# Second attention of a two-layer decoder: one score tile in fourteen exponentiated by VectorE, seven score banks

### Which function is being tuned?

```python
N_HEADS, DIM_HEAD = 16, 8
q = (x @ wq + bq).reshape(B, Sq, H, D).transpose(0, 2, 1, 3)
k = (y @ wk + bk).reshape(B, -1, H, D).transpose(0, 2, 1, 3)
v = (y @ wv + bv).reshape(B, -1, H, D).transpose(0, 2, 1, 3)
scores = jnp.einsum('bhqd,bhkd->bhqk', q, k) / jnp.sqrt(jnp.asarray(D, x.dtype))
attn = jax.nn.softmax(scores, axis=-1)
out = jnp.einsum('bhqk,bhkd->bhqd', attn, v)
out = out.transpose(0, 2, 1, 3).reshape(B, Sq, E)
return out @ wo + bo
```

### What was edited?

Score banks 0 to 6 now form one set of four and one of three, used in turn; bank 7 alone holds the sums. In every fourth unit the fourth bank takes the scores of one tile from further on in the order, which VectorE reads from the bank (clipped and scaled to powers of two) and exponentiates in float32 over SBUF: rounding, a polynomial of degree five in the rest, and a power of two made from integer bits. Two such side tiles go through the steps together, while the reads of the next two are placed between the steps. ScalarE exponentiates 4, 3, 3 and 3 tiles in four units; the sums of a group that holds a side tile wait for VectorE's result. The drain of a pass is one copy of 128 x 512, placed between VectorE's steps by a reckoned schedule; the sums of the next pass wait for it. The order of a unit's scores alternates even and odd heads.

```diff
     with ExitStack() as b8:
-        NSLOT, NBANK = 12, 3
-        ex1 = sb(b8, "ex1", [P, NSLOT, TB])
         NPASS = NQ * NB
         NTILE = 4 * FULL1 + 1
-        NU = NTILE // NBANK
-        assert NTILE % NBANK == 0 and NSLOT % NBANK == 0
...
+        TOTAL = NPASS * NTILE
+        FOUR, THREE = 4, 3
+        RUN = FOUR + THREE
+        NSLOT = 2 * RUN
+        PERIOD = 2 * RUN
+        AHEAD = 50
+        def place(tile):
             w, n = divmod(tile, NTILE)
-            return w * NG + min(n // 4, FULL1)
-        def bank(w, n):
-            return (w * NTILE + n) % (2 * NBANK)
-        def slot(w, n):
-            return (w * NTILE + n) % NSLOT
+            return w, min(n // 4, FULL1), n % 4
+        side_at = {}
+        tile, unit = AHEAD, 2
+        while tile < TOTAL - 1:
+            w, g, j = place(tile)
+            if g == FULL1:
+                tile -= 1
+                w, g, j = place(tile)
+            side_at[unit] = tile
+            tile, unit = tile + PERIOD, unit + 4
+        SIDE = [side_at[u] for u in sorted(side_at)]
+        SIDE_UNIT = sorted(side_at)
+        SIDE_OF = {tile: i for i, tile in enumerate(SIDE)}
+        NSIDE = len(SIDE)
+        assert NSIDE % 2 == 0
+        UNITS, unit, tile = [], 0, 0
+        while tile < TOTAL:
+            size = (THREE if unit % 2 else FOUR) - (unit in side_at)
+            held = []
+            while len(held) < size and tile < TOTAL:
+                if tile not in SIDE_OF:
+                    held.append(tile)
+                tile += 1
+            UNITS.append(held)
+            unit += 1
+        NU = len(UNITS)
+        assert SIDE_UNIT[-1] < NU
+        UNIT_OF = {tile: u for u, held in enumerate(UNITS) for tile in held}
+        SPOT_OF = {tile: k for held in UNITS for k, tile in enumerate(held)}
+        def base_bank(u):
+            return FOUR if u % 2 else 0
+        def base_slot(u):
+            return RUN * (u // 2 % 2) + base_bank(u)
+        def sum_of(tile):
+            w, g, j = place(tile)
+            return w * NG + g
+        def tiles_of(w, g):
+            first = w * NTILE + 4 * g
+            return [first] if g == FULL1 else [first + j for j in range(4)]
+        NSUM = NPASS * NG
+        LAST_UNIT = []
+        for v in range(NSUM):
+            units = [UNIT_OF[tile] for tile in tiles_of(*divmod(v, NG)) if tile in UNIT_OF]
+            LAST_UNIT.append(max(units + LAST_UNIT[-1:]))
+        SUMS_BEHIND = [[v for v in range(NSUM) if LAST_UNIT[v] + 2 == u] for u in range(NU + 2)]
+        UNIT_TIME = list(itertools.accumulate([len(held) + 0.25 for held in UNITS], initial=0.0))
+        def drained(w):
+            return UNIT_TIME[min(LAST_UNIT[(w + 1) * NG - 1] + 2, NU)] + 2.3
+        CHAIN = ("round", "early", "part", "power", "first", "second", "late", "third", "fourth", "last")
+        LASTS = (1.4, 1.4, 2.65, 1.4, 2.65, 2.65, 1.4, 2.65, 2.65, 2.65)
+        DRAIN_AT, now, w = {}, 0.0, 0
+        for p in range(NSIDE // 2):
+            for k, step in enumerate(CHAIN):
+                i = 2 * p + 2 if step == "early" else 2 * p + 3
+                if step in ("early", "late") and i < NSIDE:
+                    now = max(now, UNIT_TIME[SIDE_UNIT[i]])
+                if p == 0 and k == 0:
+                    now = max(now, UNIT_TIME[SIDE_UNIT[1]] + 1.4)
+                behind = all(i // 2 < p for tile, i in SIDE_OF.items() if tile < (w + 1) * NTILE)
+                if w < NPASS and behind and now + LASTS[k] / 2 >= drained(w):
+                    DRAIN_AT[p, step] = w
+                    now = max(now, drained(w)) + 1.7
+                    w += 1
+                now += LASTS[k]
+        DRAINED = w
...
+        ex1 = sb(b8, "ex1", [P, NSLOT, TB])
+        exs = sb(b8, "exs", [P, 2, 2, TB])
+        part = sb(b8, "part", [P, 2, 2, TB])
+        whole_ = sb(b8, "whole_", [P, 2, TB])
+        power = sb(b8, "power", [P, 2, TB], I32)
...
-            @block.gpsimd
-            def _(pool):
-                PL.memset(o1[:, :, :], 0.0).then_inc(S("o1_zero"), 1)
...
-                    if w * NU + u >= 2:
-                        pe.wait_ge(S("exped1"), w * NU + u - 1)
+                def scores(u):
+                    if u >= 2:
+                        pe.wait_ge(S("exped1"), u - 1)
+                    if u >= 2 and u - 2 in side_at:
+                        pe.wait_ge(S("side_read"), SIDE_OF[side_at[u - 2]] + 1)
+                    spots = [(tile, base_bank(u) + k) for k, tile in enumerate(UNITS[u])]
+                    if u in side_at:
+                        spots.append((side_at[u], FOUR - 1))
+                    rows = [[x for x in spots if place(x[0])[2] % 2 == a and place(x[0])[1] < FULL1] for a in range(2)]
+                    left = [x for x in spots if place(x[0])[1] == FULL1]
+                    if len(rows[1]) > len(rows[0]):
+                        rows.reverse()
+                    order = left + [x for pair in itertools.zip_longest(*rows) for x in pair if x is not None]
+                    for tile, b in order:
+                        last = score(tile, b)
                     last.then_inc(S("scored1"), 1)
-                def values(w, g):
+                def values(v):
...
+                    w, g = divmod(v, NG)
                     quad = w // NB
+                    for tile in tiles_of(w, g):
+                        if tile in SIDE_OF:
+                            pe.wait_ge(S("side_done"), SIDE_OF[tile] // 2 + 1)
                     if g == 0:
                         if quad >= 2 and w % NB == 0:
                             pe.wait_ge(S(f"v1_in{quad % 2}"), 16 * VIN * (quad // 2))
-                        if w >= 2:
-                            pe.wait_ge(S("o1_read"), 4 * (w - 1))
+                        if w >= 1:
+                            pe.wait_ge(S("o1_read"), w)
+                        else:
+                            pe.wait_ge(S("sums_zero"), 1)
                     for j in range(4):
-                        out = ps[32 * j:32 * j + VW, 6 + w % 2, :]
...
-                            last = M.matmul(out, V1[:, quad % 2, g, VW * j:VW * j + VW], ex1[:, slot(w, 4 * g + j), :],
+                            tile = w * NTILE + 4 * g + j
+                            if tile in SIDE_OF:
+                                i = SIDE_OF[tile]
+                                moving = exs[:, i // 2 % 2, i % 2, :]
+                            else:
+                                moving = ex1[:, base_slot(UNIT_OF[tile]) + SPOT_OF[tile], :]
...
-                for w in range(NPASS):
-                    for u in range(NU):
-                        scores(w, u)
-                        for g in range(NG):
-                            if w and ready_at(g) == NU + u:
-                                values(w - 1, g)
-                        for g in range(NG):
-                            if ready_at(g) == u:
-                                values(w, g)
-                for g in range(NG):
-                    if ready_at(g) >= NU:
-                        pe.wait_ge(S("exped1"), (NPASS - 1) * NU + ready_at(g) - 1)
-                        values(NPASS - 1, g)
+                for u in range(NU):
+                    scores(u)
+                    for v in SUMS_BEHIND[u]:
+                        values(v)
+                for u in range(NU, NU + 2):
+                    for v in SUMS_BEHIND[u]:
+                        pe.wait_ge(S("exped1"), u - 1)
+                        values(v)
             def _(act):
-                for w in range(NPASS):
-                    for u in range(NU):
-                        act.wait_ge(S("scored1"), w * NU + u + 1)
-                        over = w * NTILE + NBANK * u + NBANK - 1 - NSLOT
-                        if over >= 0:
-                            act.wait_ge(S("summed1"), group_of(over) + 1)
-                        s, b = slot(w, NBANK * u), bank(w, NBANK * u)
-                        C.activation(ex1[:, s:s + NBANK, :], ps[:, b:b + NBANK, :], ACT.Exp)\
-                            .then_inc(S("exped1"), 1)
+                for u in range(NU):
+                    act.wait_ge(S("scored1"), u + 1)
+                    if u >= 4:
+                        act.wait_ge(S("summed1"), sum_of(UNITS[u - 4][-1]) + 1)
+                    s, b, n = base_slot(u), base_bank(u), len(UNITS[u])
+                    C.activation(ex1[:, s:s + n, :], ps[:, b:b + n, :], ACT.Exp)\
+                        .then_inc(S("exped1"), 1)
             @block.vector
             def _(dve):
-                dve.wait_ge(S("o1_zero"), 1)
-                for w in range(NPASS):
+                def take(i):
+                    dve.wait_ge(S("scored1"), SIDE_UNIT[i] + 1)
+                    if i >= 4:
+                        dve.wait_ge(S("parted"), i // 2 - 1)
+                    V.tensor_scalar(part[:, i // 2 % 2, i % 2, :], ps[:, FOUR - 1, :], LOWEST_X, LOG2E, ALU.max, ALU.mult)\
+                        .then_inc(S("side_read"), 1)
```

(101 more changed lines are left out.)

### Where does the old version spend its time?

One profiled execution on the slowest core, in us unless ns is written; L12 is line 12 of the kernel. 1 busy time (PEld: TensorE's weight loads), 2 busy tenths in 40 slices (PEclk: granted clock), 3 DMA queues, 4 the chain that ended last, 5 costly groups with the idle time before them and its releaser, 6 DMA issues. The chain is left out here.

```text
span 1843.2 us, 22701 instructions
## 1 busy us (share of the span) xinstructions
PE 1566.4 (85%) x8229; PEld 601.5 (33%) x8229; DVE 857.6 (47%) x2331; ACT 1373.5 (75%) x1441; POOL 156.9 (9%) x154
## 2 busy tenths in 40 slices
PE   5689788898988984594789999999999999995896
PEld 3464244554554553543211111111111111112342
DVE  7677999999999998565220000000000000003334
ACT  5736778887887875312279999999999999993432
POOL 3640111111102011010000000000000000000000
PEclk8769899999999997697669999999999999998998
DMA  4340869869679698360000003200310000003200
GB/s 118 119 129 0 159 142 206 180 155 228 149 162 218 152 205 211 87 167 27 5 18 1 1 1 44 33 1 1 50 27 1 1 1 1 1 1 98 92 1 12
DMA packets 70414, 147.59 MB, mean 80 GB/s; under 512 B 22121, under 2 KB 40770, under 8 KB 69370
## 3 DMA queue, kind: packets, MB, share of 16 engines
q0 software_dynamic: 13616, 75.73, 20.6%
q1 hardware_dynamic: 56250, 69.50, 13.9%
q10 hardware_dynamic: 432, 0.85, 0.1%
HBM read 56.82 MB, written 14.02 MB: 38 GB/s over the span
## 5 line engine op out<-in xcount | busy, mean ns | idle before, releaser
L1937 ACT ACTIVATE ex<-ps 128x1536 f32<-128x1536 f32 x536 | 721.9, 1493 | 6.0 <-PE ps L1891 5.9
L1906 PE MATMUL ps<-ex,V 128*9 128x512 f32 x3200 | 419.8, 597 | 0.5 <-ACT ex L1937 0.4
L851 PE MATMUL ps<-K,qst 128*128 128x512 f32 (+1 forms) x832 | 393.6, 604 | 31.3 <-ACT srow L921 22.1
L1891 PE MATMUL ps<-Q,K 52*128 52x512 bf16 (+1 forms) x1632 | 322.7, 385 | 39.1 <-ACT ex L1937 34.2
L1947 DVE COPY o<-ps 9x512 f32<-9x512 f32 x32 | 22.0, 687 | 714.2 <-PE ps L1910 713.5
L1052 DVE MAX8 cand<-srow 128x8 f32<-128x200 f32 (+1 forms) x1024 | 318.3, 358 | 9.0 <-ACT srow L921 8.9
L1012 DVE SCALAR_TENSOR_TENSOR both<-srow,top,both 128x1536 f32<-128x1536 f32 (+1 forms) x128 | 239.3, 1870 | 24.6 <-ACT both L938 24.2
L921 ACT COPY srow<-ps 128x1024 f32<-128x1024 f32 (+1 forms) x224 | 205.0, 924 | 47.4 <-PE ps L851 46.4
L938 ACT ACTIVATE both<-srow,shift 128x1536 f32<-128x1536 f32 (+1 forms) x128 | 209.4, 1638 | 22.5 <-DMA both<-both 20.9
L1891 PEld LDWEIGHTS ps<-Q,K 52*128 52x128 bf16 (+1 forms) x1632 | 60.7, 94 | 448.2 <-ACT ex L1937 433.2
L851 PEld LDWEIGHTS ps<-K,qst 128*128 128x128 f32 x832 | 150.8, 198 | 168.0 <-issue 116.4
(11 more groups left out here) (331 smaller groups left out, 1056.5 us busy)
## 6 DMA issues: line engine op xcount, KB each, us to landing
both<-both POOLq DMA_DIRECT2D x69, 768.0 KB, 8.7
v_ring<-v_rows SPq DMA_DIRECT2D x84, 256.0 KB, 4.6
both<-both POOLq DMA_DIRECT2D x23, 898.0 KB, 13.1
K<-k_parts SPq DMA_DIRECT2D x48, 204.0 KB
k_parts<-kl SPq DMA_DIRECT2D x12, 384.0 KB, 2.7
shares<-share_rows SPq DMA_DIRECT2D x8, 512.0 KB, 9.5
V<-v_rows SPq DMA_DIRECT2D x4, 900.0 KB, 6.5
v_rows<-v1g SPq DMA_DIRECT2D x12, 288.0 KB, 3.7
```

Source lines behind the costliest of these rows:

```text
L851: last = M.matmul(ps[:, BANK_OF[item] + b, 0:c1 - c0], qst[:, h, :], K0[:, c0:c1], start=True, stop=True)
L1891: last = M.matmul(out, K1[rows_, quad % 2, hh // 2, keys], Q1[rows_, 4 * quad + hh, tb * TB:(tb + 1) * TB], start=True, stop=True, tile_po ...
L1906: last = M.matmul(out, V1[:, quad % 2, g, VW * j:VW * j + VW], ex1[:, slot(w, 4 * g + j), :], start=g == 0, stop=False, tile_position=(0, ...
L1937: C.activation(ex1[:, s:s + NBANK, :], ps[:, b:b + NBANK, :], ACT.Exp)\
```

### How long did it take before?

| what | before |
|---|---|
| time, median of 3 runs | 1838.1 us (1837.76 to 1845.25) |
| the profiled execution's own span | 1843.2 us |
| second attention, first to last exponential (L1937) | 942.2 to 1670.1 us |
| ScalarE busy, whole span | 1373.5 us (75%) |
| TensorE matmul busy, whole span | 1566.4 us (85%) |
| VectorE busy, whole span | 857.6 us (47%) |
| exponentials, 536 of 128 x 1536 | 721.9 us busy, 6.0 us idle before them |
| copies of sums, 32 of 9 x 512 | 22.0 us busy, mean 687 ns |

### What was predicted before the run?

The prediction took ScalarE to bound the second attention, with TensorE close behind. From 1838 us it took off 51 for tiles leaving ScalarE and 2 for the last drain, and added 15 for waits: 1800 us, range 1784 to 1822.

### Faster or slower?

Run time went down by 1.4%.

The kernel with the change took 1812.4 us (median of 4 runs, 1811.6 to 1815.9) against 1839.2 us of the kernel before, run beside it: a ratio of 0.986, 95% interval 0.984 to 0.988. That is 27 us less; the forecast was 1800 us, 38 less than the median it started from.

What follows compares the result with a forecast made beforehand.

Steps and rivals of the forecast that it cites:

- ScalarE sets the pace, and 51 us leave it: Second attention: ScalarE is the bound; about 110 of 1,608 tiles leave it, fourteen tiles cost 5.76 us instead of 6.22, 51 us less.
- TensorE needs 5.55 us per fourteen tiles, if four scores still go as two pairs: Second attention, scores and sums: TensorE stays below ScalarE's 5.76 us per fourteen tiles, with 0.2 us to spare.
- VectorE fits, with 10.3 us per two side tiles: VectorE's steps and reads for two side tiles: 10.3 us against 11.5 us available, so VectorE does not take over.
- The slower rival: Wide VectorE steps each pay 0.3 us more, 13 us per 28 tiles; VectorE sets the pace, about 1868 us; slower 0.09.
- The sums of the next pass wait for the drain, 10 us: Seven pass boundaries: first sums wait for the drain behind VectorE's chain, 1 to 1.5 us each, 10 us given back.
- A side tile's sums follow by fifteen units and its chain needs as long, a tie, 5 us: Side tiles: sums follow scores by 21.6 us, VectorE's chain needs 17.3 plus 4.5 us; 5 us allowed for waits.
- Sum: The whole kernel: 1838 - 51 - 2 + 15 = 1800 us, with 15 us given back to new waits.
- the single drain: End of the second attention: the last drain is one copy instead of four of 0.687 us, 2 us less.

### Why the forecast held, and what in it was wrong

The forecast was 1800 us with a range of 1784 to 1822; the kernel took 1812.4 us, 27 us faster than before where 38 had been forecast. Direction and range held, but too little was given back: one condition failed, and two terms were mis-sized in opposite directions. That the total missed by no more than 12 us is in part luck: a price for the drain that was too high and 5 us of waits that the new banks saved, which nobody had forecast, made up for a part of the rest.

The main cause of what was measured: ScalarE did lose 51 us of work, and 30 us of it went into new waits (it lost 44 us between its first and last exponential, and 15 before). For two thirds of them TensorE, held up in two ways, is the shown cause: by units of four that hold a side tile and whose four scores did not pair, and by sums that waited for VectorE's result. With the side tiles taken 58 instead of 50 tiles ahead the waits for VectorE's steps vanish, ScalarE loses 36 us and the kernel takes 1804.1 us; with 59, where most scores pair as well, ScalarE loses 24 us and the kernel takes 1795.7 us. The last third, from 15 to 24 us, stays open.

- *ScalarE sets the pace, and 51 us leave it.* Right. Units of three and four start 1.330 and 1.757 us apart at full pace, so a tile costs 0.427 us and an instruction 0.05 more; 460 units then take 661 us against 713 of 536 units before. The Trainium skill (Perfetto Trace Analysis, section "Optimizing Scalar/DVE Operations") gives a data-access overhead of about 51 ns for a ScalarE instruction on PSUM; the trace agrees, with 1.330 - 3 x 0.427 = 0.05 us.
- *TensorE needs 5.55 us per fourteen tiles, if four scores still go as two pairs.* This is the step that failed. The condition does not hold in 86 of the 112 units with a side tile: their scores hold TensorE 0.75 us instead of 0.54, 18 us over the stage. TensorE's work alone comes to about 666 us, above the 661 of ScalarE, and not below it. The prediction could have settled it from the diff, by writing out which tiles a side unit holds: the even and odd heads alternate, and the side tile falls on the half that already has two. The Trainium skill (TensorE: Matmul & The Clock Gate, section "The mechanism") says that matmuls overlap in the array when they sit on different row groups; the trace agrees, 0.535 us for two and two against 0.75 for three and one (the two scores of a pair start 4 ns apart, and one that is left alone starts 0.22 us after the score before it).
- *VectorE fits, with 10.3 us per two side tiles.* Right as a load: the wide steps took 1.22 us, the scalar steps 0.69 and the reads 0.69, and it waited between them. The slower rival, in which VectorE's steps cost so much that it sets the pace, did not come: dependent steps started 1.26 us apart. Its sum was also too high, as 0.3 us more for each of six wide steps makes 12.1 us of the 10.3, not 13.
- *The sums of the next pass wait for the drain, 10 us.* Mis-sized, too high: TensorE's idle time that ended with a drain adds up to 1.9 us. Around the seven ends of passes, nine units each, ScalarE lost 6.5 us in all before, 7.2 with the new banks and no side tile, and 10.8 with side tiles 59 ahead, where no other wait for VectorE is left: some 1 to 4 us for the drain, and not 10. (With the change itself it was 15.3 us, but there waits for side results fall into these units too.)
- *A side tile's sums follow by fifteen units and its chain needs as long, a tie, 5 us.* The tie was seen, and priced too low. The first tile of a pair, which waits for the second, has its result 22.8 us after its scores (median), and its sums start 23.3 us after them. TensorE waited some 13 us for such results, and in those stretches the eight units around a pair of side tiles took 12.55 us instead of 12.1. At one end of a pass, where the drain had pushed VectorE's steps back, TensorE waited 1.78 us and its granted clock then fell from 1.00 to 0.50 for some 4 us, which cost ScalarE about 3 us more than the other ends. With one tile less of distance the kernel took 1818.8 us although most of its scores paired; with that distance and one step of VectorE's chain left out, 1790.0 us.
- *Sum.* 15 us had been allowed for new waits. ScalarE lost 30 us more to waits than before (44 against 15).

Part of the gain did not need the side tiles: the banks in fours and threes with one bank of sums, without any side tile, took 1826.9 us against 1837.8 of before. Of these 11 us some 4 are ScalarE's 76 instructions fewer and 2.6 the single drain, both in the forecast; 5 are fewer waits (ScalarE lost 10 us instead of 15), and they were not. The side tiles themselves, with ScalarE 48 us shorter in work (661 us against 709), shortened the stage by 13 us with 50 tiles ahead and by 32 with 59.

What stays open: with 59 tiles ahead ScalarE still loses 24 us. The starts show 10.8 us of it at the passes' ends (1 to 2 us each) and most of the rest as delays of 0.1 to 0.2 us at single units. That these come from TensorE and ScalarE waiting for one another over two sets of banks, or from the 27 unpaired units that are left, is not shown: no run took them apart.

### What carries over to other kernels?

When work moves to an engine with spare time, price its latency beside its load: count the time from input to result and compare it with the distance in the schedule at the *new* pace, and treat a tie as a loss: a late result stopped TensorE here, and with it the scores that stood behind those sums in its program. Count that time from the first member of a group that is worked on together: here the first tile of a pair was late in 38 of 56 pairs, and the second never. When two engines are within a few per cent of each other, write out for some units what each instruction of the second one pairs with; an extra member in a unit can break a pairing that cost nothing before. And test the parts of such a change alone and in pairs: pairing most of the scores was worth 8 us with the results in time, and nothing where it came with later results.

### What did the runs show of the hardware?

The recorded time of a ScalarE instruction is not its cost. Exponentials of three banks had a mean of 1493 ns before, 1460 with the change and 1776 with its banks and no side tile, though ScalarE is close to full pace in the first and the last of these (starts mostly 1.330 us apart behind a unit of three). By-form groups of the kernel before, of the one with the change, and of the one without side tiles:

```profile
L1937 ACT ACTIVATE ex<-ps 128x1536 f32<-128x1536 f32 x536 | 721.9, 1493 | 6.0 <-PE ps L1891 5.9
```

```profile
L2043 ACT ACTIVATE ex<-ps 128x1536 f32<-128x1536 f32 x341 | 484.7, 1460 | 16.9 <-PE ps L1971 12.1
```

```profile
L2042 ACT ACTIVATE ex<-ps 128x1536 f32<-128x1536 f32 x229 | 406.8, 1776 | 1.5 <-PE ps L1970 1.4
```

All three means are longer than 1.330 us: the records of neighbours overlap, and without side tiles they overlap most. Why they are longest there is not shown; input that lay ready for longer is not the reason, as in that kernel the units whose scores had ended 0.30 us before the start have records of 1.98 us, and those with 0.74 us have 1.55. What an instruction costs the engine is read from the distance of the starts.
